# Eight layers on one core: low-rank layer in one pass, 8-bit layer on three engines, attention maxima four slots earlier

## The diff under test

`ternary_ffn` only stands at another place in the file. The rest is this.

**Low-rank layer**: one loop of 26 rounds, written out. The normalising is on ScalarE; the softmax is done for groups of 4 batches; `xTs` and its copy are gone; the output of batch b runs 9 rounds after its transpose, and `zw` of b one round before its output. The three loops are, in order, ScalarE's, VectorE's and TensorE's.

```diff
+    A_LAG, W_LAG, Y_LAG = 2, 8, 9
+                for r in range(B + 3):
+                    if r < B:
+                        take_xT(r)
+                    if r + 2 < B:
+                        normalize(r + 2)
+                    if 0 <= r - 1 < B:
+                        take_proj(r - 1)
...
+                        lengths((r - 1) // GROUP - 1)
...
+                        exponents((r - 2) // GROUP - 1)
...
+                for r in range(B + Y_LAG + 1):
+                    if 0 <= r - W_LAG < B:
+                        times_z(r - W_LAG)
...
+                        choose((r - A_LAG) // GROUP - 1)
+                    if 0 <= r - Y_LAG < B:
+                        residual(r - Y_LAG)
...
+                        weigh((r - A_LAG) // GROUP - 1)
...
+                for r in range(B + Y_LAG + 1):
+                    if r < B:
+                        transpose_x(r)
+                    if 0 <= r - Y_LAG < B:
+                        output(r - Y_LAG)
+                    if 0 <= r - 1 < B:
+                        project(r - 1)
+                    if 0 <= r - W_LAG < B:
+                        weights(r - W_LAG)
...
+                    if 0 <= r - A_LAG < B:
+                        gate(r - A_LAG)
```

**8-bit layer**. Block 1: ScalarE normalises (32 instructions, 8 to a group), VectorE reduces 8 tiles in one instruction, between the weights' steps; weights are rounded in float32 and transposed so, without the pass to bf16; ScalarE takes 512 columns at once. Blocks 2 and 3, written out (block 2: ScalarE, VectorE, GpSimd; then block 3: VectorE, GpSimd):

```diff
+                    for k in range(B):
+                        silu(k, 0)
+                        if k + 3 < B:
+                            scale_x(k + 3)
+                        silu(k, 1)
+                        silu(k, LAST)
+                        act.wait_ge(u_ready, NG * (k + 1))
+                        for cc in (2 * LAST, 2 * LAST + 1):
+                            ins = nc.scalar.activation(up[:, cc % 2, :], pU[LAST][:, cc % 2 * S:(cc % 2 + 1) * S], ACT.Copy,
+                                                       scale=up_scale[:, cc:cc + 1])
...
+                    for k in range(B):
+                        gated(k, 0)
+                        if k + 1 < B:
+                            take_aT(k + 1)
+                        if k + 2 < B:
+                            round_x(k + 2)
+                        gated(k, 1)
+                        if k:
+                            largest(k - 1)
...
+                        nc.gpsimd.tensor_tensor(hT[:, 2 * LAST:FC, k * S:(k + 1) * S], up[:, :, :], sg[:, 2 * LAST:FC, :],
+                                                ALU.mult).then_inc(last_ready, 1)
...
+                    for k in range(B):
+                        if k + 1 < B:
+                            clip_h(k + 1)
+                        scale_y(k)
+                        if k:
+                            stats(k - 1)
...
+                        pool.wait_ge(y_taken, k + 1)
+                        nc.gpsimd.tensor_tensor(x_b, x_b, yt[k % 2][:, :, :], ALU.add).then_inc(x_new, 1)
```

**16-wide attentions**:

```diff
-    S_SLOT = [i * 14 // H for i in range(H)]
-    FILL_SLOT = {"k": 0, "q": 1, "v": 4, "out": 8, "xnT": 11, "mT": 15}
+    STACKS = 4
+    S_AT = [i * 14 // H - H - 4 for i in range(H)]
+    FILL_SLOT = {"k": 0, "q": 1, "v": 4, "out": 8, "xnT": 11, "mT": 12}
...
-                if b >= 3:
-                    sp.wait_ge(t_ready, H * (b - 2))
+                if b >= STACKS:
+                    sp.wait_ge(t_ready, H * (b - STACKS + 1))
...
             load_ctx(1)
-            load_ctx(2)
             for b in range(B):
                 restack(b)
-                if b + 3 < B:
-                    load_ctx(b + 3)
+                if b + 2 < B:
+                    load_ctx(b + 2)
...
-                    if h == 15 and 0 <= r + 1 < B:
+                    if h == 12 and 0 <= r + 1 < B:
                         take_mT(r + 1)
...
             def maximum(b, i):
                 n = H * b + i
+                if i == 0 and b:
+                    dve.wait_ge(m_lo, b)
...
-                    if h == 14 and 0 <= r + 1 < B:
+                    if h == 11 and 0 <= r + 1 < B:
                         split_max(r + 1)
```

More of the change, by code:

```diff
@@ L3547 @@
-EXPERTS = 8
-TILE = 256
-MAX_TILES = 2 * B * S // TILE + EXPERTS
 def build(nc, dram):
```

2065 lines of the change are left out of this document (1011 added, 1054 removed).

## The program it belongs to

```python
x = x + L0_xattn(ln(x), ctx, ctx)   # 16 heads, 16 wide, biases
x = x + L0_ffn(ln(x))               # ternary weights, 8-bit activations
x = x + L1_xattn(ln(x), ctx, ctx)   # mLSTM
x = x + L1_ffn(ln(x))               # base product plus one of 4 low-rank experts
x = x + L2_xattn(ln(x), ctx)        # 16 heads, 64 wide
x = x + L2_ffn(ln(x))               # 8-bit weights and activations
x = x + L3_xattn(ln(x), ctx, ctx)   # 16 heads, 16 wide; its values are the keys
x = x + L3_ffn(ln(x))               # top 2 of 8 experts

def L1_ffn(x):
    base = x @ W.T
    proj = l2norm(x @ Wp.T + bp)                  # 64 wide
    lw = softmax(proj @ l2norm(sim) * exp(temp))  # 4 experts
    ret = where(expert == argmax(lw), lw, 0)
    return base + sum(ret[e] * (x @ Wd[e].T) @ Wu[e].T for e in range(4))

def L2_ffn(x):                  # one scale for the whole tensor, twice
    xq = quant(x, sigmoid(clip_x) * max(abs(x)) / 127)
    h = silu(xq @ quant_rows(w_gate).T) * (xq @ quant_rows(w_up).T)   # 704 wide
    return quant(h, sigmoid(clip_down) * max(abs(h)) / 127) @ quant_rows(w_down).T
```

## Where the time went without the edit

| | value |
|---|---|
| median of 3 runs | 3403.6 us |
| the profiled execution | 3408.52 us |
| its span, first to last instruction | 3406.7 us |
| mean granted TensorE clock | 0.923 of 2.4 GHz |
| busy: TensorE, VectorE, ScalarE, GpSimd | 83%, 56%, 36%, 25% of the span |

### One profiled run, no edit

The page is one execution under the profiler, slowest core; times in us unless marked ns, Lnnn a source line. Parts: engine busy times, 40 slices in busy tenths (PEclk is TensorE's granted clock), DMA queues, the critical chain, the costliest instruction groups (busy, mean ns, idle before and its releaser), DMA issues. The chain is left out here.

```text
span 3406.7 us, 50410 instructions
## 1 busy us (share of the span) xinstructions
PE 2818.3 (83%) x18594; PEld 1951.8 (57%) x18594; DVE 1909.7 (56%) x4320; ACT 1216.5 (36%) x2403; POOL 865.9 (25%) x723
## 2 busy tenths in 40 slices
PE   2999994979665999999999954549999745999998
PEld 1555552657544566666666633335555444888887
DVE  4777766846733565555555558957777541222222
ACT  1444447834431333333333334414444400111111
POOL 1455550001200111111111110015555353222222
PEclk8999997989897999999999977779999857999999
DMA  6666631010001000000000000066666232332332
GB/s 140 130 112 112 109 60 38 1 56 1 6 1 57 7 4 7 4 7 4 7 4 7 1 28 0 0 120 127 117 115 117 41 141 58 67 79 58 87 67 34
DMA packets 155689, 181.57 MB, mean 53 GB/s; under 512 B 24128, under 2 KB 132960, under 8 KB 155488
## 3 DMA queue, kind: packets, MB, share of 16 engines
q1 hardware_dynamic: 132256, 145.13, 20.5%
q0 software_dynamic: 14496, 20.36, 3.2%
q10 hardware_dynamic: 8736, 13.37, 1.2%
HBM read 129.10 MB, written 49.71 MB: 52 GB/s over the span
## 5 line engine op out<-in xcount | busy, mean ns | idle before, releaser
L907 POOL TENSOR_TENSOR L2x_halves_sum<-L2x_probs 128x512 f32<-128x512 f32 x128 | 163.1, 1275 | 909.9 <-ACT L2x_probs L921 909.9
L2000 PE MATMUL L3f_pH<-L3f_xgT,L3f_W 128*128 128x256 f32 x1184 | 266.3, 383 | 9.3 <-ACT L3f_hT L2029 8.5
L2008 PE MATMUL L3f_pY<-L3f_W,L3f_hT 128*128 128x256 f32 x1184 | 261.7, 379 | 0.0
L2000 PEld LDWEIGHTS L3f_pH<-L3f_xgT,L3f_W 128*128 128x128 f32 x1184 | 226.5, 192 | 43.2 <-ACT L3f_hT L2029 10.9
L2008 PEld LDWEIGHTS L3f_pY<-L3f_W,L3f_hT 128*128 128x128 f32 x1184 | 222.1, 190 | 28.7
L2411 DVE TENSOR_REDUCE L0x_mx<-L0x_pS 128x2 f32<-128x512 f32 x256 | 170.8, 687 | 112.2 <-PE L0x_pS L2539 111.9
L2290 ACT ACTIVATE L0x_probs<-L0x_pT 128x512 f32<-128x512 f32 x256 | 151.2, 599 | 227.7 <-PE L0x_pT L2555 227.3
L2290 ACT ACTIVATE L3x_probs<-L3x_pT 128x512 f32<-128x512 f32 x256 | 151.5, 597 | 211.9 <-PE L3x_pT L2555 211.4
L2411 DVE TENSOR_REDUCE L3x_mx<-L3x_pS 128x2 f32<-128x512 f32 x256 | 169.5, 686 | 100.4 <-PE L3x_pS L2539 99.2
L2267 POOL TENSOR_TENSOR L0x_halves<-L0x_probs 128x512 f32<-128x512 f32 x128 | 164.5, 1289 | 206.2 <-ACT L0x_probs L2290 205.5
L2029 ACT ACTIVATE L3f_hT<-L3f_pH,L3f_b 128x256 f32<-128x256 f32 x148 | 69.5, 474 | 412.4 <-PE L3f_pH L2000 347.5
(11 more groups left out here) (586 smaller groups left out, 6268.4 us busy)
## 6 DMA issues: line engine op xcount, KB each, us to landing
L0x_k_stack<-L0x_k_parts_dram SPq DMA_DIRECT2D x128, 128.0 KB, 4.9
L3x_k_stack<-L3x_k_parts_dram SPq DMA_DIRECT2D x128, 128.0 KB, 5.0
L0x_q_stack<-L0x_q_parts_dram SPq DMA_DIRECT2D x32, 384.0 KB, 9.2
L3x_q_stack<-L3x_q_parts_dram SPq DMA_DIRECT2D x32, 384.0 KB, 9.2
L3f_W<-in_L3f_W ACTq DMA_DIRECT2D x12, 1024.0 KB
L3f_xg<-tokens_by_expert SPq DMA_DIRECT2D x38, 260.0 KB
L0x_k_parts_dram<-L0x_k_parts SPq DMA_DIRECT2D x16, 384.0 KB, 6.0
L0x_q_parts_dram<-L0x_q_parts SPq DMA_DIRECT2D x16, 384.0 KB, 3.4
```

The source lines that it names most:

```text
L907: nc.gpsimd.tensor_tensor(halves_sum[n % 2][:, :, :], probs[n % 2][:, :, 0, :], probs[n % 2][:, :, 1, :], ALU.add).then_inc(halved, 1)
L2000: ins = nc.tensor.matmul(pH[c % 4][:, 0:TILE], W1[par][:, kc, c * P:(c + 1) * P], xgT[:, kc, :], start=kc == 0, stop=kc == KC - 1)
L2008: ins = nc.tensor.matmul(pY[j][:, 0:D], hT[:, c, j * P:(j + 1) * P], W2[par][:, c, :], start=c == 0, stop=c == HCH - 1)
```

## Expected

TensorE bounds L0x, VectorE L2f, and L1f is a chain of waits. Gains of 59 (low-rank), 18, 13 and 5 (8-bit blocks) and 25 (attentions) sum to 120: 3403.6 - 120 = 3284 us, range 3250 to 3322.

## On the chip

The kernel now needs 3.6% less time.

| | before | after | ratio, 95% interval |
|---|---|---|---|
| median | 3403.9 us (4 runs, 3403.3 to 3404.8) | 3279.6 us (4 runs, 3277.0 to 3282.3) | 0.9635 [0.9618, 0.9651] |
| profiled span, clock | 3406.7 us, 0.923 | 3275.2 us, 0.935 | |

A forecast was written before the change was run, and what follows sets the result against it.

The forecast's parts named there:

- Low-rank layer, -59: L1f: the next norm stands at 1025 instead of 1083.8, -59 us; bounds -62 and -38.
- the 1.76 us wait is gone because `zw` is made a round ahead: L1f, rounds 16 to 24: TensorE no longer waits for `zw`; 3.1 us a round, 28 us for nine.
- Block 1, -18: 8-bit layer: normalising goes to ScalarE, with four VectorE reductions; block 2 begins at 2044 instead of 2062.4, -18 us.
- Block 2, -13: 8-bit layer: 16 rounds with start and end take 82.5 instead of 96 us, -13 us; bounds -18 and -8.
- Two engines at the same length that wait for each other: I take 4.7: Block 2: VectorE and ScalarE, each 4.5 us a round with waits, together make a round of 4.7 us.
- My own lower bound, 4.4: Block 2: the shortest round allowed for, 4.4 us, which would give -18 us.
- Block 3, -5: 8-bit layer: GpSimd's addition and VectorE's clipping exclude each other; 3.4 us a round, 60.5 instead of 66.4 us, -5 us.
- no lock: Block 3 rival, chance 0.15: `clip_h` starts beside GpSimd, L1f reaches full rate; 16 us more gain, 3268 us.
- Attentions, -25: L0x and L3x: new score places remove TensorE's waits for maxima and `mT`, 15 and 10 us, -25 us.
- the stall only moves: Attentions rival, chance 0.12: `mT` waits for `split_max` as long as the score waited; 25 us less gain, 3309 us.
- slower: Attentions rival, chance 0.03: stack loads take over 28 us, TensorE stands at slot 12; at 5 us a round, 3449 us.
- The clock: Rival, chance 0.13: TensorE partly at 1.2 GHz; L1f rounds 0-8 +8, 16-24 +13, L2f's block 2 +12; 3317 us.

The follow-up runs named there:

- the last run: The four edits together, plus the rounding of x in block 2 of the 8-bit layer moved from VectorE to GpSimd: 3249.9 us, 0.9527.
- the late addition: Kernel after, with GpSimd's block 3 addition held back until VectorE has clipped and subtracted the batch after the next, statistics a batch later: 3271.1 us, 0.9608.
- three buffers: Kernel after, with three buffers for each attention stack instead of four: 3276.6 us, 0.9605.
- e_one_up: Kernel after, ScalarE taking one of the last pair's two up columns in block 2 from round 1: L2f 176.7 us; total 3255.8 us, not comparable.
- the four edits together: Kernel after with late block 3 addition, attentions' normalising in slot 8, low-rank weights ahead of output, root from the exponential's table: 3246.5 us, 0.9517.

## Looking back

### Why the prediction was right, and where it wasn't

That the total came out 4 us from the forecast is in part luck: the 8-bit layer gave 13 us more than foreseen and the attentions 8 less.

**Low-rank layer, -59 against -61.9: right, with errors that partly cancel.** Start 9.6 us (10.9 foreseen), rounds 0 to 8 27.4 (30), rounds 9 to 15 32.0 (35), rounds 16 to 24 33.7 (30), tail 2.8. The mechanism of each stretch was right: ScalarE's 2.83 us a round, with two loads in the open; then TensorE's, full. Two terms were mis-sized: 3.0 for 2.83 and 5.0 for 4.51. On ScalarE I put 0.26 us between instructions on top of 2.74 busy, and there are 0.09. On TensorE I added up durations (2.05, 2.83 and 0.38) and took off too little, but consecutive matmuls of 256 columns start every 0.22 us where one lasts 0.38; in the order of time, from start to start, the output takes 2.59 us, the weights 0.21 and the rest of the round 1.71. The step that failed is "the 1.76 us wait is gone because `zw` is made a round ahead". It is a round ahead by number, but in TensorE's order nothing stood between the weights and the output that needs them once transposes, projections and gates had ended; moving one line gave 6 us. The two errors are about 7 us (with 1.3 at the start) and 4 us and of opposite sign.

**Block 1, -18 against -20.0: right.** The clip's DMA did hold ScalarE until 1942.0, 12.8 us behind the norm.

**Block 2, -13 against -20.8: the term that was mis-sized.** "Two engines at the same length that wait for each other: I take 4.7" was a margin without a row behind it. VectorE runs 4.17 us a round without a wait, and less on ScalarE changed nothing. The engines wait on semaphores a batch apart, with double buffers between. Nor were they of the same length, ScalarE having 3.86; the nearest to that is the last run, where ScalarE has 3.85 and the round is VectorE's own 3.91, without a wait. My own lower bound, 4.4, was still too long: VectorE's terms added up to 4.3 where they take 4.17 from start to start, and the rest was for waits that don't exist.

**Block 3, -5 against -8.3: the mechanism was right, and its round to 0.03 us.** 3.4 us a round foreseen, 3.37 measured; the clipping takes 1.60, 1.7 times its 0.94. The rival "no lock" falls, by the trace and by the late addition. What was off is the margin around the rounds: up to its last statistics (2102.7) the block takes 58.2 us, 16 x 3.37 and 4.3, where I gave 6 around 16 x 3.4, and one more for the last addition.

The Trainium skill, page "SBUF — State Buffer", section "Who interferes with whom", names the lock and says that it depends on the form of VectorE's instruction. The rows agree on two forms of the same operation: `tensor_scalar` from SBUF to SBUF is shut out (0.94 to 1.60 us, 0.40 to 1.25), that from PSUM (`aT`, 0.68 us beside a GpSimd instruction of 1.93 us) is not.

**Attentions, -25 against -17: a step that failed.** I followed the maxima and `mT` through VectorE's new order and found the place of the normalising only as something ahead of `split_max`. What TensorE itself wants from it, the fill with x in slot 11, I had costed at nothing. It is the rival "the stall only moves" in part: it moved to another reader, 0.4 to 0.6 us a round instead of 1.18. And the start cost 1.8 us in L0x (first exponential 97.3 instead of 95.5), 1 foreseen. SP's queue was foreseen rightly: the loads moved ahead and nobody waited for them, not even with three buffers. In the rival "slower" one sum is wrong: with the 25 us not gained, the kernel would lose from 95/28 = 3.4 us a round and not from 4.3. No run came near either.

**The clock.** The rival's event took place in part and cost little. In L1f rounds 0 to 2 and 7 and 8 ran mostly at 1.2 GHz (a projection 1.91 us at 917.6 instead of 1.03); there TensorE's round was 2.6 us from start to start (916.68, 919.27, 921.88) and fitted beside ScalarE's 2.83 but for one wait of 0.29. From round 9 to the tail the clock was full, and the forecast's +13 for rounds 16 to 24 did not come. In L2f's block 2 the first rounds were at the lower level too, and where that lasted longer (`e_one_up`, the four edits together) it cost 1.9 us more, of the 12 that the rival had. The busy list of the kernel after in L1f:

```profile
914.00:925.00 11.00, 9.31 (x43) 7.26 (x44) 0.54 (x4) 10.08 (x21) 0.00 (x0) 0.67 0.01 3
...
960.00:970.00 10.00, 10.00 (x61) 8.70 (x62) 4.40 (x13) 7.10 (x15) 0.00 (x0) 1.00 0.00 0
```

### What to carry to other kernels

When work is spread over more engines, sum a round from start to start of neighbouring instructions in the order of time, not from their durations, and add no margin without a row for engines of nearly the same length between which there are double buffers. When an instruction moves in one engine's order, ask of every step around it who reads its result next, not only of the step that the change is about; then look whether an order alone, without any work saved, takes the last waits away: three changes of order were worth 27 us here (13.1, 7.9 and 6.0, read from the stretches), one of them an added wait that keeps two engines out of each other's way.

### What was not expected of the hardware

A wait added on GpSimd, with VectorE's statistics a batch later, made the kernel faster by 8 us: an instruction that starts at once can hold up another engine's for longer than it gains. GpSimd's `tensor_scalar` on 512 columns took 1.93 us, its `tensor_tensor` on as many 1.30 us, though the first reads half the data. VectorE was not the reason: the first three, beside which VectorE stood idle nearly throughout, took 5.70 us together.
